# Second mixture of experts: choices sorted by expert into 15 tiles of 128 rows instead of every token through every expert

### What does this kernel compute?

```python
logits = xt @ gate_w.T                                   # xt: layer norm of x, 512 x 256; 8 experts
_, idx = jax.lax.top_k(logits + beta, 2)                 # two experts for each token
probs = sigmoid(take_along_axis(logits, idx))
c = zeros(512, 8).at[arange, idx].add(probs)
g = einsum('bh,ehm->bem', xt, gate_proj_w)               # 256 -> 512, every expert
u = einsum('bh,ehm->bem', xt, up_proj_w)
eo = einsum('bem,emh->beh', silu(g) * u, down_proj_w)    # 512 -> 256
combined = einsum('beh,be->bh', eo, c)                   # 6 of 8 weights are 0
x = x + combined + (silu(xt @ Sg) * (xt @ Su)) @ Sd      # one shared expert, every token
```

### Which lines change?

The 1024 choices (512 tokens, TOP = 2) are sorted by expert. Each expert's choices fill whole tiles of 128 rows, so at most ROUTED = 8 + 7 = 15 tiles are needed, and 15 are always run; rows that no choice fills are zeros. The shared expert takes SHARED = 4 tiles, one for each 128 tokens, and runs first. TILES = 19. In more detail:

- `route` stops after the sigmoid (8 + 1 small DVE operations fewer); POOL makes the constants of the sort beside it.
- Sorting, in the mixture's stage: DVE marks each choice's expert (`find_choices`, 4 operations), PE makes ranks and counts (`rank_choices`, 3 matmuls into bank 7), DVE works out the first tile of each expert, each choice's slot and each tile's expert (`place_tiles`, `place_choices`, `name_experts`, 12 operations). All of this stands ahead of the split of the first `up` weights in DVE's list.
- POOL scatters the rows of `xn` by their slots into a cleared DRAM tensor `x_slots` (8 indirect transfers of 128 rows of 1 KB); SP loads them back as tiles (two transfers: tiles 0 and 1, tiles 2 to 14).
- A routed tile has its own weights: SP reads the tile's expert number from SBUF into a register (`value_load`) and fetches all three parts, 15 times 1.5 MB, into three raw slots. Each is split anew: two hi/lo parts by ACT and DVE, the third by ACT and POOL (`split_down`).
- Tokens are now the rows of a product: stationary 128x128 of turned tokens, moving 128x512 of weights. So `hidden` has tokens as rows and is turned by the PE (4 transposes, `turn_hidden`); a routed tile's rows are turned too (2 transposes, `turn_x`). Copies to hi and lo come out of PSUM.
- The result of a routed tile is copied (`keep_y`) and stored in DRAM (`y_slots`). After the last store POOL gathers (8 indirect transfers), and DVE adds the 8 pieces, scaled.
- In `l1x_output` one expert (the shared one) is fetched instead of two, and `x_slots` is cleared (1.9 MB of zeros from SBUF).

The new instruction lists, cut:

```diff
@@ sync
+                def fetch(i):
+                    slot = (i + 1) % RAW_SLOTS
+                    if i + 1 >= RAW_SLOTS:
+                        sp.wait_ge(w_hi_ready, 3 * (i + 2 - RAW_SLOTS))
+                        sp.wait_ge(w_lo_ready, 2 * (i + 2 - RAW_SLOTS))
+                        sp.wait_ge(wd_lo_ready, i + 2 - RAW_SLOTS)
+                    expert = sp.value_load(sort.expert[0:1, i:i + 1], min_val=0, max_val=EX - 1)
+                    fetch_expert(s, sp, slot, routed, expert)
+                sp.wait_ge(experts_ready, 1)
+                for i in range(2):
+                    fetch(i)
+                sp.wait_ge(scattered, 16 * CHOICES)
+                load_x(0, FIRST_X, x_in[0])
+                load_x(FIRST_X, ROUTED, x_in[1])
+                for i in range(2, ROUTED):
+                    fetch(i)
+                    if i >= 5:
+                        store_y(i - 5)
+                for i in range(ROUTED - 5, ROUTED):
+                    store_y(i)
@@ tensor
+                rank_choices()
+                for n in range(TILES):
+                    gate_up(n)            # up waits for w_lo_ready >= 2 * lot(n) + 2
+                    if 0 <= n - SHARED + 1 < ROUTED:
+                        turn_x(n - SHARED + 1)
+                    if n >= 1:
+                        down(n - 1)
+                    turn_hidden(n)        # waits for hidden_ready >= n + 1
                 down(TILES - 1)
@@ scalar
+                split(0, 0)
                 for c in range(DC):
                     act.activation(x_hi[:, c, :], xnT[:, c, :], ACT.Copy).then_inc(x_hi_ready, 1)
+                split(0, 1)
+                split(0, 2)
+                for n in range(TILES):
+                    if n >= 1:
+                        keep_hT(n - 1)
+                    if n >= SHARED:
+                        split(lot(n), 2)
...
+                    act.activation(silu[:, n % 2, :], psum[:, n % 2, :], ACT.Silu).then_inc(silu_ready, 1)
+                    if SHARED <= n + 1 < TILES:
+                        split(lot(n + 1), 0)
+                        keep_xT(n + 1 - SHARED)
+                        split(lot(n + 1), 1)
+                keep_hT(TILES - 1)
@@ vector
+                find_choices()
...
+                split(0, 0)
+                place_tiles()
+                place_choices()
+                name_experts()
+                split(0, 1)
+                for n in range(TILES):
+                    if n >= 1:
+                        keep_hT(n - 1)
+                    if n >= 2:
+                        keep_y(n - 2)
+                    dve.wait_ge(silu_ready, n + 1)
+                    dve.wait_ge(up_done, n + 1)
...
+                    dve.tensor_tensor(hidden[:, n % 2, :], silu[:, n % 2, :], psum[:, 2 + n % 2, :],
                                       ALU.mult).then_inc(hidden_ready, 1)
...
+                    if SHARED <= n + 1 < TILES:
+                        split(lot(n + 1), 0)
+                        keep_xT(n + 1 - SHARED)
+                        split(lot(n + 1), 1)
...
+                for t in range(TT):
+                    dve.wait_ge(gathered[t], 16 * TOP)
...
+                        dve.scalar_tensor_tensor(core.x[:, t, :], picked[:, j, :], sort.weight[:, j:j + 1],
+                                                 core.x[:, t, :], ALU.mult, ALU.add).then_inc(x_added, 1)
@@ gpsimd
+                split_down(0)
+                pool.wait_ge(s.cleared, 16)
+                pool.wait_ge(slots_ready, 1)
+                for j in range(CHOICES):
+                    pool.indirect_dma_start(s.x_slots[:, :], bass.IndirectOffsetOnAxis(sort.slot[:, j:j + 1], 0),
+                                            xn[:, j % TT, :], None).then_inc(scattered, 16)
+                for i in range(ROUTED):
+                    split_down(i + 1)
+                pool.wait_ge(y_stored, 16 * ROUTED)
+                for t in range(TT):
+                    for k in range(TOP):
+                        j = k * TT + t
+                        pool.indirect_dma_start(picked[:, j, :], None, s.y_slots[:, :],
+                                                bass.IndirectOffsetOnAxis(sort.slot[:, j:j + 1], 0)).then_inc(gathered[t], 16)
```

More of the change, by code:

```diff
@@ L1975 @@
 MT = M1 // P
+TOP = 2
+CHOICES = TOP * TT
+ROUTED = CHOICES + EX - 1
+PAD = 4
+RAW_SLOTS = 3
 def routed_weights(core):
@@ L2038, in weight_part @@
[L2038 to L2042 removed]
+        x_slot = core.sbuf(ctx, "x_slot", [P, ROUTED, D])
+        xT_hi = core.sbuf(ctx, "x_slotT_hi", [P, 2, DC, P], F32R)
+        xT_lo = core.sbuf(ctx, "x_slotT_lo", [P, 2, DC, P], F32R)
+        silu = core.sbuf(ctx, "silu1", [P, 2, M1])
@@ new lines, in l1_mixture @@
+        silu_ready, hidden_ready = sem("silu_ready"), sem("hidden_ready")
+        h_turned, hT_hi_ready, hT_lo_ready = sem("h_turned"), sem("hT_hi"), sem("hT_lo")
+        x_turned, xT_hi_ready, xT_lo_ready = sem("x_turned"), sem("xT_hi"), sem("xT_lo")
+        y_kept, y_stored = sem("y_kept"), sem("y_stored")
+        sorting, ranked = sem("sorting"), sem("ranked")
+        slots_ready, experts_ready = sem("slots_ready"), sem("experts_ready")
+        scattered = sem("x_scattered")
+        x_in = [sem(f"x_slots_in{i}") for i in range(2)]
@@ new lines, in l1_mixture, with lot, first_of, last_of @@
+        gathered = [sem(f"y_gathered{t}") for t in range(TT)]
+        x_added = sem("x_added")
+        routed, _ = routed_weights(core)
+        SHARED = TT
+        TILES = SHARED + ROUTED
+        FIRST_X = 2
+        def lot(n):
+            return max(n - SHARED + 1, 0)
+        def first_of(lot):
+            return 0 if lot == 0 else lot + SHARED - 1
+        def last_of(lot):
+            return lot + SHARED - 1
+        def x_parts(n):
+            if n < SHARED:
+                cols = slice(n * P, (n + 1) * P)
+                return x_hi[:, :, cols], x_lo[:, :, cols]
+            return xT_hi[:, (n - SHARED) % 2, :, :], xT_lo[:, (n - SHARED) % 2, :, :]
@@ new lines, in product @@
+                def product(n, bank, which):
+                    hi, lo = x_parts(n)
+                    slot = lot(n) % 2
+                    passes = [(x, w, c) for x, w in ((hi, w_hi), (hi, w_lo), (lo, w_hi)) for c in range(DC)]
+                    for k, (x, w, c) in enumerate(passes):
+                        if k == 4 and which == 0:
+                            if n < SHARED:
+                                pe.wait_ge(x_lo_ready, DC)
+                            else:
+                                pe.wait_ge(xT_lo_ready, n - SHARED + 1)
+                        last = pe.matmul(psum[:, bank, :], x[:, c, :], w[:, slot, which, c, :],
@@ new lines, in down @@
+                def down(n):
+                    pe.wait_ge(hT_lo_ready, n + 1)
+                    pe.wait_ge(wd_lo_ready, lot(n) + 1)
+                    if n == 1:
+                        pe.wait_ge(slots_ready, 1)
+                    if n >= 2:
+                        pe.wait_ge(y_kept, n - 1)
+                    passes = [(h, w, m) for h, w in ((hT_hi, wd_hi), (hT_hi, wd_lo), (hT_lo, wd_hi)) for m in range(MT)]
+                    for k, (h, w, m) in enumerate(passes):
+                        last = pe.matmul(psum[:, 6 + n % 2, 0:D], h[:, n % 2, m, :], w[:, lot(n) % 2, m, :],
+                                         start=k == 0, stop=k == len(passes) - 1)
+                    last.then_inc(down_done, 1)
```

347 lines of the change are left out of this document (219 added, 128 removed).

### What does the profiler show before the change?

The page is one execution under the profiler, slowest core; times in us unless marked ns, Lnnn a source line. Parts: engine busy times, 40 slices in busy tenths (PEclk is TensorE's granted clock), DMA queues, the critical chain, the costliest instruction groups (busy, mean ns, idle before and its releaser), DMA issues. The chain is left out here.

```text
span 1980.9 us, 32624 instructions
## 1 busy us (share of the span) xinstructions
PE 1798.7 (91%) x13272; PEld 1265.8 (64%) x13272; DVE 996.1 (50%) x1518; ACT 1025.9 (52%) x1395; POOL 669.1 (34%) x331
## 2 busy tenths in 40 slices
PE   6889999999899999999999675869999999666999
PEld 2567777777677777777766444448446644444887
DVE  3576666666766757666640354247003400374665
ACT  1245555555555555555531332126998799334443
POOL 2007666575555757566663121012000100100000
PEclk9899999999999999999988788889999899877999
DMA  5450000000303000000030200024653555201220
GB/s 194 119 207 7 6 15 3 17 7 9 99 1 130 20 6 17 6 17 1 1 85 1 64 0 1 19 64 121 137 102 70 102 97 97 86 1 33 95 91 18
DMA packets 80804, 107.38 MB, mean 54 GB/s; under 512 B 22088, under 2 KB 63792, under 8 KB 76560
## 3 DMA queue, kind: packets, MB, share of 16 engines
q1 hardware_dynamic: 78160, 103.75, 19.9%
q10 hardware_dynamic: 2496, 1.54, 0.3%
HBM read 62.77 MB, written 21.50 MB: 43 GB/s over the span
## 5 line engine op out<-in xcount | busy, mean ns | idle before, releaser
L793 POOL TENSOR_TENSOR sums<-sums,probs 128x1024 f32<-128x1024 f32 x224 | 533.0, 2379 | 315.7 <-ACT probs L830 299.1
L894 DVE TENSOR_REDUCE part_max<-psum_banks 128x2 f32<-128x1024 f32 (+1 forms) x256 | 312.6, 1224 | 130.6 <-PE psum_banks L1075 128.6
L830 ACT ACTIVATE probs<-psum_banks 128x1024 f32<-128x1024 f32 x240 | 233.5, 1021 | 117.4 <-PE psum_banks L1125 116.9
L2519 ACT ACTIVATE probs<-psum_banks,k_inv_norm 128x1024 f32<-128x1024 f32 x256 | 257.9, 1212 | 2.7 <-PE psum_banks L2534 2.6
L885 DVE TENSOR_TENSOR keys<-psum_banks,keys 64x512 fp32r<-64x512 f32 x256 | 176.2, 688 | 156.0 <-ACT keys L806 151.8
L1139 PE MATMUL psum_banks<-probs,values 128*64 128x256 f32 x2048 | 251.2, 388 | 0.0
L806 ACT ACTIVATE keys<-psum_banks 64x512 fp32r<-64x512 f32 x256 | 151.6, 592 | 173.5 <-PE psum_banks L1043 169.8
L1139 PEld LDWEIGHTS psum_banks<-probs,values 128*64 128x64 f32 x2048 | 136.8, 138 | 87.2 <-issue 31.2
L2546 PE MATMUL psum_banks<-probs,values 128*32 128x256 f32 x2048 | 166.3, 398 | 2.3 <-ACT probs L2519 2.3
L813 ACT ACTIVATE values<-psum_banks 128x512 f32<-128x512 f32 x128 | 76.7, 599 | 171.8 <-PE psum_banks L1062 171.8
L1107 PEld LDWEIGHTS psum_banks<-q_hi,keys 128*128 128x128 f32 x1024 | 142.6, 194 | 13.3 <-issue 2.0
(11 more groups left out here) (432 smaller groups left out, 2886.3 us busy)
## 6 DMA issues: line engine op xcount, KB each, us to landing
k_pairs<-keys SPq DMA_DIRECT2D x192, 128.0 KB, 4.2
c_parts<-ctx_parts SPq DMA_DIRECT2D x48, 256.0 KB, 4.3
wk_pair<-wkv_parts SPq DMA_DIRECT2D x16, 256.0 KB, 2.9
wv_quad<-wkv_parts SPq DMA_DIRECT2D x8, 512.0 KB, 3.7
ctx_parts<-cA_hi SPq DMA_DIRECT2D x2, 2048.0 KB, 11.1
ctx_parts<-cA_lo SPq DMA_DIRECT2D x2, 2048.0 KB, 13.0
ctx_parts<-cB SPq DMA_DIRECT2D x2, 2048.0 KB, 17.7
w_gate_up<-in_L_ffn_gate_proj_w SPq DMA_DIRECT2D x8, 512.0 KB, 3.8
```

What stands on the lines that cost most here:

```text
L793: pool.tensor_tensor(sums[:, :, :, :], probs[:, 0, :, :, :] if step == 1 else sums[:, :, :, :], probs[:, step % SLOTS, :, :, :], ALU.add). ...
L830: act.activation(probs[:, step % SLOTS, :, :, :], scores, ACT.Exp, scale=SCALE0).then_inc(p_ready, 1)
L894: dve.tensor_reduce(part_max[:, :, i, c], psum[:, bank:bank + 2, 0:width], AX, ALU.max).then_inc(m_read, 1)
L2519: act.activation(probs[:, step % PROB_SLOTS, :, :], psum[:, bank:bank + 2, :].rearrange("p t (a q) -> p (t a) q", q=L), ACT.Exp, scale=inv ...
```

### How fast was the old version?

| | us |
|---|---|
| median of three runs | 1972.55 |
| the profiled execution, its own time | 1982.63 |
| span of its trace | 1980.9 |
| last stage: first instruction of the mixture, last of it | 1819.02, 1977.24 |
| PE busy over the span | 1798.7 (91%) |
| DVE, ACT, POOL busy | 996.1, 1025.9, 669.1 |
| moved by DMA | 107.38 MB |

### Did it help?

New time over old: 0.983, so faster.

The changed kernel takes 1940.68 us (median of four runs, 1940.66 to 1947.3), the one before 1972.58 in the same comparison (1970.94 to 1972.98): ratio 0.983, 95% interval 0.981 to 0.985. That is 31.9 us less; 31 were forecast.

A forecast was written before the change was run, and what follows sets the result against it. The prediction took the mixture to be bound by the PE's number of matmuls. Start 26.7, routed tiles 81.3 and end 20.6 made 128.6 us, 31 us less than before: 1941.5 us, range 1926 to 1969.

The forecast's parts named there:

- The circle of DVE's halves: Routed tiles: `hidden`, first weight half, `xT_lo`, second half, then the next `up`, closing at 5.27 us a tile.
- the lock: Routed tiles: DVE's weight halves and POOL's third part, both reading SBUF, exclude each other; 5.4 us a tile instead of 5.27.
- The port: SBUF access shared by DVE and POOL: DVE's first half waits for POOL's split, making a routed tile 5.4 us, not 5.27.
- The weights' way: Raw slot of routed weights: split, register load r, fetch and ACT take 13.9 + r against 16.2 us; hides under r 2.3.
- Rival D: Weight fetches bind in the routed tiles, by r of 4 or contention with stores: 7 us more, 1949; inside own 70% case.
- The start: Mixture's beginning to the end of `up(3)`, with sort, first splits and shared tiles: 26.7 us, cold start taken at 1.0.
- 1.00 from the second tile: Sign for the forecast: the PE's granted clock is at its full 1.00 (2.4 GHz) from the mixture's second tile.
- The scatter: Start: 8 scatters on POOL, 2.1 us landing, 2.5 for SP's load; hidden behind the shared tiles up to c = 1.74.
- c: POOL's price of one indirect transfer, in scatters at the start and gathers at the end: taken as 1.2 us, between 0.47 and 2.34.
- Rival A: Indirect transfers on POOL are dear: slower from c = 3.4 us on; at 4.5, 48 us more, 1990; chance 12%.
- Rival B: Routed tiles: POOL gets the port between DVE's two halves, circle 7.2 us, 27 us more, 1968.5; chance 12%.
- Rival C: PE clock falls in the tiles; a cold tile takes about 9.2 us, half of them cold 29 us more, 1970; chance 6%.

The follow-up runs named there:

- e7: Changed kernel with weights fetched, awaited and released by thirds, and ACT and DVE splitting the first half one tile sooner; mixture 120.2 us against 128.0.
- e1: Changed kernel with POOL's subtraction of the third weight part replaced by three memsets that only write; mixture 124.8 us against 128.0.
- e2: Changed kernel with ACT's copy of the third weight part moved from ahead of SiLU to behind it; mixture 149.7 us against 128.0.
- e3: Changed kernel with four more indirect scatters, into spare DRAM, ahead of the eight; mixture 129.6 us against 128.0.
- e4: Changed kernel without the gathers and adds of each token's second choice (4 of 8 each); mixture 121.7 us against 128.0.
- e10: e7's weight transfers by thirds, but ACT and DVE split in the changed kernel's order; mixture 126.9 us against the changed kernel's 128.0.
- e11: Changed kernel with gathers and their adds done for the first 64 partitions only; mixture 128.3 us against 128.0.
- e6: Changed kernel with each token's choices ordered by expert, first choices gathered after the 14th store, second after the last; mixture 125.0 us against 128.0.
- e8: Changed kernel with the edits of e5, e6 and e7 together; mixture 117.9 us, whole time 1933.13 us, ratio 0.980.
- e9: As e8, but the second routed tile's weights are fetched behind the rows of tiles 0 and 1; mixture 120.9 us, whole time 1934.24 us, ratio 0.980.
- e5: Changed kernel with DVE splitting both weight halves ahead of the sort and taking POOL's shared third part behind it; mixture 126.2 us against 128.0.

### Why was the prediction right?

The sum was 128.6 us, the mixture took 128.0. By its terms:

| term | predicted | measured |
|---|---|---|
| start, to the end of `up(3)` | 26.7 | 28.7 |
| 15 routed tiles | 81.3 | 79.3 |
| end, from there | 20.6 | 20.0 |

The sum has a slip: fifteen tiles at 5.4 are 81.0 us, as said above it, not 81.3.

**The circle of DVE's halves held, in its place and nearly in size.** Without the lock it was put at 5.27; unlocked tiles take 5.09, PE's weight loads wait for `w_gate_up_lo` in every tile, and e7, which takes one half out of the circle, falls to the PE's 4.87. The four DVE operations take 3.3 us from the start of `hidden` to the end of the second half instead of 3.5, since each begins up to 0.1 us before the end that is recorded for the one ahead, a term that my sum of durations left out.

**The port** was predicted to cost 0.13 us in each tile; it costs 0.25 in every second one. A tile that the lock has lengthened puts the next half nearly out of POOL's reach, and the one after it back in. With no lock at all (e1) there was no gain in the sum of the routed tiles, in which ACT waited for weights for 6.6 us: a cover that I had not named. The Trainium skill's rule (SBUF — State Buffer, "Who interferes with whom") has it that a DVE instruction with two inputs in SBUF and a GpSimd one that reads SBUF exclude each other for the whole instruction. e1 and e2 agree: a half takes 1.22 us without POOL's reading and 2.57 beside it, and in the changed kernel and in e2 the half ends 1.1 us after POOL does.

**The weights' way** was said to hide while r, the register load, stays under 2.3 us. From POOL's end to SP's next issue it is about 0.8 us; in e7, where that wait is followed by a fetch without a register load, it is 0.18, so r is about 0.6. But I took landings from a kernel that used a fifth of the DMA engines; at 0.87 the last third lands in 7.3 us, not 5.7. With that my circle takes 13.9 + 1.6 + 0.6 = 16.1 us against three tiles of 5.29, 15.9: on the edge, where I had it hide. The sign I gave for being wrong, ACT waiting for a transfer, did show, five times for 3.8 us, of which the pitches over 5.34 show 1.3 as lost. Rival D, at a fifth of its price.

**The start was sized wrong by 2.0 us,** and the term is the cold clock, put at 1.0 us. The sort and the lock were where I put them (the sums stood for 1.9 us), and the second half ended at 9.7 instead of 10.1. But the granted clock was low until 1826.3. So `up(0)` took 2.9 us where six matmuls at full clock take 1.6, so it ended at 12.7 instead of 12; then `gate_up(1)` took 4.83 us instead of 2.75, and its turn before it 1.11 instead of 0.44. "1.00 from the second tile" is refuted for this execution. The clock rose 18.5 to 19.1 us into the mixture in six kernels (the changed one, e2, e3, e4, e10, e11) and 12.6 us into it in e6 and e7, which have the same order up to there (e6 two small operations more) and `hidden(0)` at the same moment of the stage. Windows of 1 us, the last low one of the changed kernel and the first high one of e7 (columns as in rows 1), 18.7 and 13.6 us into the mixture at their ends:

```profile
1825.00:1826.00 1.00, 1.00 (x4) 0.71 (x4) 0.00 (x0) 0.12 (x1) 0.70 (x2) 0.50 1.07 403
...
1821.00:1822.00 1.00, 0.15 (x2) 0.04 (x1) 0.78 (x2) 0.00 (x0) 0.71 (x1) 0.96 1.00 332
```

`hidden(0)` to `hidden(1)` is 4.3 us there instead of 6.8. So 2.5 us of the start are not in the kernel's order at all; what decides is open.

**The scatter hides up to c = 1.74:** the scatter did hide, at 1.27, but the bound and its reason are wrong. I let eight issues and 2.1 us of landing set the moment. In truth the scatters landed after 6.2 us (median), behind two sets of weights on which my working spent no term; e3 shows that POOL could be 5 us later (as if c were 1.9) for 0.2 us, e8 and e9 that the weights ahead in the DMA engines were the late part (5.2 against 2.4 us).

**c was put at 1.2**; measured 1.27 for a scatter, 1.25 for a gather, the first one 2.0. Rival A needed 3.4. **Rival B**'s price is real, but not in this order of ACT (e2). **Rival C** is the cold start above, once; the granted clock was 1.00 through all routed tiles.

That the sum came within 0.6 us is partly luck: the start was put 2.0 too short, the tiles 2.0 and the end 0.6 too long. With the clock of e6 and e7 the mixture would have taken 125.5 us (an estimate, 128.0 less the 2.5).

### What carries over to other kernels?

When work is taken from the engine that bounds, write the next circle down as a list with times and look at which operation stands twice in it: here one half of a split moved a tile ahead took the routed tiles from 78.0 (e10) to 73.9 us (e7), all but the first of them at the PE's own 4.87, with no operation faster. Landing times are valid only at the DMA load at which they were read: the third part of the weights landed in 5.7, 7.3 and 9.0 us at a DMA share of 0.20, 0.87 and 0.95. Once transfers are near 0.9 of the engines, issue them in the order in which they are due, in pieces. 1.5 MB too many ahead of the small urgent rows (e8), or 1.66 MB of rows that are due late ahead of the next weights (e9), stalled the engine that bounds. A row of transfers at a fixed price each is shortened by fewer instructions, not by fewer rows, and by an earlier begin only as far as its inputs allow.

### What did the runs show of the hardware?

- An indirect transfer with 128 row addresses costs POOL 0.96 us and 0.30 between two, whether its rows go to DRAM or come from it; with 64 rows 0.90. Gathers land in 2.7 us on free engines, scatters in 6.2 behind 3 MB of weights (medians).
- DVE operations with an input in PSUM are not longer beside POOL: in e7 POOL reads from 1863.70 to 1866.11, and `hidden` (0.69) and `x_slotT_lo` (0.42) run inside that.
- After the PE had stood still for 2.2 us in e5 and 2.1 in e8, its clock was low for some 3 us of matmuls and then high again; after 3.4 us in e9 for some 5.5. Single gaps of 1.8 us (e3) and 1.6 (e6), 1.7 us in every tile (e2), and the 0.2 to 0.3 us in each tile of the changed kernel left it at 1.00. How long the PE stands does not decide it alone: ahead of the first `turn_hidden` it stands for 2.1 us in e8 and 2.3 in e9, and the clock fell behind it in e8 and not in e9.
- The moment at which the clock rises at the start of the mixture differed by 6 us (12.6 and 19 us into it) between kernels with the same order of work up to there, which is worth 2.5 us.
